# Which of VectorE and GpSimd masks the softmax tiles of a cross-attention layer

## The chip, the cores and the metric

One core of one Trainium2 chip runs the whole program as one launch. The metric is the device time of one execution in microseconds (us). TensorE does the matrix products, VectorE and GpSimd elementwise work, ScalarE the exponentials and copies; the queues of SyncE and ScalarE start transfers. In the rows, PE is TensorE (PEld its weight loads), DVE is VectorE, ACT is ScalarE, POOL is GpSimd.

## The reference, cut to what matters

A decoder of two layers on x (16 batches of 56 tokens, width 128, 16 heads of 8), each layer with cross-attention to a context of 1500 keys per batch and a feed-forward block. The change touches the cross-attention of layer 1 alone:

```python
qh = (q @ Wq.T + bq).reshape(b, s, H, DK).transpose(0, 2, 1, 3)
kh = (k @ Wk.T + bk).reshape(b, -1, H, DK).transpose(0, 2, 1, 3)
vh = (v @ Wv.T + bv).reshape(b, -1, H, DK).transpose(0, 2, 1, 3)
scores = jnp.einsum('bhqd,bhkd->bhqk', qh, kh) / np.sqrt(DK)
scores = jnp.where(mask == 0, jnp.float32(-1000000000.0), scores)
attn = jax.nn.softmax(scores, axis=-1)
x = jnp.einsum('bhqk,bhkd->bqhd', attn, vh)
```

All is float32. The mask has one entry per query and key and is the same for all batches and heads.

## The kernel before, in words

The stages run one after the other: cross-attention of layer 0, feed-forward of layer 0 (self-attention and experts), cross-attention of layer 1, feed-forward of layer 1. In cross-attention the 1500 keys of a batch are 12 tiles of 125 keys. A tile's scores (125 keys by 16 heads by 56 queries) come from four matmuls (`scores`, L540) into one of two PSUM buffers; ScalarE writes the exponentials into SBUF (`exps`, L674), into one of eight slots of `prob`. In layer 1 the mask is applied afterwards, as a product in place: `mask` multiplies two neighbouring tiles of `prob` (125 by 1792 numbers) by the 0/1 table `keep`. "Mask 4" below is the instruction for tiles 4 and 5, and so on; there are six per batch. VectorE does masks 0, 2, 4, 6 and 10 (L846), GpSimd mask 8 (L1025). `products` (L563, "quad" 0, 1, 2) multiplies four masked tiles by the values, 64 matmuls for each quad, and adds them up over the three quads in the PSUM bank `out_bank`.

The 16 batches are a software pipeline. Every engine runs `body(t, u, ...)` for batch b, twelve steps kt = 0 to 11; 14 bodies are in a loop, the last two are written out. At step kt, TensorE issues the scores of tile kt + 4; at steps 8 to 11 these are tiles 0 to 3 of the next batch n = b + 1. It issues quad 0 at step 3, quad 1 at step 7, quad 2 at step 11. Between them it projects the values of n (L489) and, at steps 5 to 7, the keys of batch b + 2 (`keys`, L483). The keys go through ScalarE (`high`, L661), then VectorE (`low`, L764), and after the third piece VectorE's `bound` takes the largest key magnitude (L769) and scales it (L772).

The order of VectorE's work is fixed by the program. In body b: mask 4, `judge` (L798, L800), mask 6, three times `low`, `bound`, mask 10, mask 0 of n, mask 2 of n, `shifts` (L783 to L787), and `finish` of batch b (L853 to L866). `finish` reads `out_bank` with L853 and L856 and then counts up `pv_read`; TensorE waits for that before quad 0 of the next batch, because quad 0 starts to overwrite the bank:

```python
if quad == 0:
    pe.wait_ge(v_done, n * NVC + NVC)
    pe.wait_ge(pv_read, n + 1)
```

GpSimd's queue in body b holds a test of a flag (`exact`) and mask 8 of b, nothing more. Nothing in the program orders GpSimd's instructions against VectorE's, other than through the tiles.

Of the kernel before, what the change touches and what calls it, by code (L numbers as in the profile page):

```python
# [26 lines left out]
KT, NKT = 125, 12  # L27
# [12 lines left out]
QUAD = 4  # L40
NVC = NKT // VC
LAG = 4
NP = 8
POOLED = (8, 9)


VALUES_AT = {0: (0, 1), 1: (2, 3), 2: (4, 5), 4: (6, 7), 10: (8, 9), 11: (10, 11)}
# [27 lines left out]
def program(nc, a, out):  # L75
    ctx = ExitStack()
    with ctx:
# [162 lines left out]
        def cross_attention(L):  # L240
            own = ExitStack()
            with own:
                def s(name):
                    return sem(f"L{L}_{name}", own)

                def t_(name, shape, dt=F32):
                    return sb(f"L{L}_{name}", shape, dt, own)

                masked = L == 1
# [43 lines left out]
                pooled_done = s("pooled_done")  # L293
# [5 lines left out]
                s_done, exp_done, keep_done, pv_done, pv_read, fin = (  # L299
                    s(n) for n in ("s_done", "exp_done", "keep_done", "pv_done", "pv_read", "fin"))  # L300
# [8 lines left out]
                def slot_of(p, kt):  # L309

                    return (NKT * p + kt) % NP

                def batches(eng, body):

                    with eng.Fori(0, B // 2 - 1) as t:
                        body(t, 0, True, True)
                        body(t, 1, True, True)
                    body(B // 2 - 1, 0, True, False)  # L320
                    body(B // 2 - 1, 1, False, False)

                def after(t, u, k):

                    return t * 2 + (u + k), (u + k) % 2, t + (u + k) // 2
# [92 lines left out]
                with nc.Block() as block:  # L418
# [59 lines left out]
                    def _(pe):  # L478
# [66 lines left out]
                        def products(n, p, quad):  # L545

                            if quad == 0:
                                pe.wait_ge(v_done, n * NVC + NVC)
                                pe.wait_ge(pv_read, n + 1)
                            if masked:  # L550
                                pairs = (NKT - len(POOLED)) // 2
                                pe.wait_ge(keep_done, n * pairs + min(QUAD * (quad + 1) // 2, pairs))
                                if QUAD * (quad + 1) > POOLED[0]:
                                    pe.wait_ge(pooled_done, n + 1)
                            else:
                                pe.wait_ge(exp_done, n * NKT + QUAD * (quad + 1))
                            for kt in range(QUAD * quad, QUAD * quad + QUAD):
                                for r in range(2):
                                    for g in range(NG):
                                        h = HG * g + 2 * r  # L560
                                        m = TW if kt == 0 else TM
                                        at = TM * (NTL * kt + 2 * g + r)
                                        last = nc.tensor.matmul(  # L563
                                            out_bank[GD * g:GD * g + m, 2 * S * r:2 * S * r + 2 * S],
                                            v_flat[:, p, at:at + m], prob[:, slot_of(p, kt), h:h + 2, :],
                                            start=kt == 0 and r == 0, stop=kt == NKT - 1,
                                            tile_position=(0, GD * g), skip_group_check=True)
                            if quad == NKT // QUAD - 1:
                                last.then_inc(pv_done, 1)
# [190 lines left out]
                    def _(dve):  # L760
# [81 lines left out]
                        def mask(n, p, kt):  # L842

                            dve.wait_ge(exp_done, n * NKT + (kt + 2))
                            two = prob[:, slot_of(p, kt):slot_of(p, kt) + 2, :, :]
                            nc.vector.tensor_tensor(two, two, keep[:, kt:kt + 2, :].unsqueeze(2)  # L846
                                                    .broadcast_to([KT, 2, H, S]), ALU.mult).then_inc(keep_done, 1)
# [107 lines left out]
                        dve.wait_ge(abs_done, 2)  # L955
                        bound(1, 1)
                        if masked:
                            for kt in range(0, LAG, 2):
                                mask(0, 0, kt)
                            shifts(1)  # L960
                        else:
                            dve.wait_ge(parted, 4)
                            dve.wait_ge(parted_late, 4)

                        def body(t, u, nxt, nxt2):
                            b = t * 2 + u
                            n, p, m = after(t, u, 1)
                            n2, p2, m2 = after(t, u, 2)
                            for kt in range(NKT):
                                if masked and kt % 2 and (kt + LAG) % NKT not in POOLED:  # L970
                                    if kt + LAG < NKT:
                                        mask(b, u, kt + LAG - 1)
                                    elif nxt:
                                        mask(n, p, kt + LAG - 1 - NKT)
                                if not masked and nxt and kt == SHIFTS_AT:
                                    shifts(n)
                                if not masked and nxt and kt == 2:
                                    values(n, p, 0)
                                if not masked and nxt and kt == QUERIES_AT:
                                    queries(n, p)  # L980
                                if not masked and nxt and kt == JUDGE_AT[L]:
                                    values(n, p, 1)
                                if nxt and kt == JUDGE_AT[L]:
                                    judge(n)
                                if nxt2 and LOW_AT[L] <= kt < LOW_AT[L] + NKC:
                                    low(n2, p2, kt - LOW_AT[L])
                                if nxt2 and kt == KMAX_AT[L]:
                                    bound(n2, p2)
                                if nxt and kt == VEXACT_AT[L]:
                                    exact(n, p)  # L990
                            if not masked and nxt:
                                values(n, p, 2)
                            if masked and nxt2:
                                shifts(n2)
                            finish(b)
                        batches(dve, body)


                    @block.gpsimd
                    def _(pool):  # L1000
                        def exact(n):
                            pool.wait_ge(flag_done, n + 1)
                            pool.sem_inc(passed_pool, 1)
                            wide_range = pool.value_load(flag[0:1, 0:1], min_val=0, max_val=1)
                            with pool.If(wide_range > 0):
                                pool.wait_ge(ex_red, n * (2 * NKT + 3) + (2 * NKT + 1))
                                pool.sem_inc(passed_pool, 1)
                                pool.partition_all_reduce(all_max[:, :, :].rearrange("p h s -> p (h s)"),
                                                          run_max[:, :, :].rearrange("p h s -> p (h s)"), 128,
                                                          RMAX).then_inc(ex_red, 1)  # L1010
                            with pool.Else():
                                pool.sem_inc(ex_red, 1)
                        if not masked:

                            for p in range(2):
                                pool.memset(ks[p][96:128, :, :].bitcast(F32), 1.0).then_inc(ks_ones, 1)
                            pool.wait_ge(ks_ones, 2)
                        exact(0)

                        def mask(n, p):  # L1020

                            kt = POOLED[0]
                            pool.wait_ge(exp_done, n * NKT + (kt + 2))
                            two = prob[:, slot_of(p, kt):slot_of(p, kt) + 2, :, :]
                            nc.gpsimd.tensor_tensor(two, two, keep[:, kt:kt + 2, :].unsqueeze(2)  # L1025
                                                    .broadcast_to([KT, 2, H, S]), ALU.mult).then_inc(pooled_done, 1)

                        def body(t, u, nxt, nxt2):
                            if nxt:
                                exact(after(t, u, 1)[0])  # L1030
                            if masked:
                                mask(t * 2 + u, u)
                        batches(pool, body)


# [817 lines left out]
```

## Time and profile before

| | us |
|---|---|
| median of 3 runs | 899.53 |
| lowest, highest | 898.13, 901.15 |
| the profiled execution, its own time | 903.75 |
| its span, first to last instruction | 902.0 |

| engine | busy, share of the span |
|---|---|
| TensorE matmul | 83% |
| VectorE | 66% |
| ScalarE | 60% |
| GpSimd | 13% |

The profiled execution is one run of its own, 4.2 us above the median. Its span leaves out 1.75 us at the ends. Shares are means over stages with different limits; the cross-attention of layer 1 runs from about 538 to 847 us of the span.

### The profile page before, as it was taken

To read this page: it belongs to the slowest core of one execution; us is meant where nothing else is said; L and a number is where in the kernel's file an instruction comes from. 1 tells how busy PE (TensorE), PEld (TensorE's weight loads), DVE (VectorE), ACT (ScalarE), POOL (GpSimd) and SP (SyncE) were. 2 spreads that over 40 slices of the span, in tenths; PEclk is the share of its full clock that TensorE was granted. 3 is DMA by queue.
4 is the path that set the end of the run, shared out by engine and by line. 5 is a ranking of instruction groups with operands and counts; after the bars stand their busy time and mean duration, and the time that the engine had idled before them with its cause. 6 is when DMAs were issued, how large, how long until landed. Compare 5 with 4: busy or idle time off the path is not lost. (4 is left out here: it accounts for less than half of the span.)

```text
span 902.0 us, 26071 instructions
## 1 busy us (share of the span) xinstructions
PE 752.7 (83%) x9891; PEld 583.9 (65%) x9892; DVE 592.3 (66%) x1163; ACT 536.8 (60%) x744; POOL 120.1 (13%) x68
## 2 busy tenths in 40 slices
PE   3788999999999865676999688999999999998624
PEld 1476788778777753355566446777777777777513
DVE  6554455555555334883445586888888888888586
ACT  2775776677667633343322257778877788777122
POOL 5100000000000001910000001111221112211150
PEclk9999999999999996556899889999999999999665
DMA  3787577767875600001011247777567775672000
GB/s 122 158 195 162 137 170 177 195 141 176 190 180 137 137 8 15 1 1 35 19 47 35 75 104 159 170 189 169 137 154 177 187 166 137 162 173 45 1 24 21
DMA packets 34710, 105.66 MB, mean 117 GB/s; under 512 B 11443, under 2 KB 17584, under 8 KB 34664
## 3 DMA queue, kind: packets, MB, share of 16 engines
q1 hardware_dynamic: 29768, 80.46, 40.3%
q10 hardware_dynamic: 4896, 24.58, 8.9%
q8 instruction: 29, 0.48, 0.2%
q14 instruction: 17, 0.14, 0.1%
HBM read 30.59 MB, written 0.46 MB: 34 GB/s over the span
## 5 line engine op out<-in xcount | busy, mean ns | idle before, releaser
L540 PE MATMUL scores_ps<-qs,ks 128*125 128x224 f32 x1536 | 282.0, 310 | 23.0 <-ACT L_prob L674 18.5
L540 PEld LDWEIGHTS scores_ps<-qs,ks 128*125 128x125 f32 x1536 | 201.7, 189 | 88.4 <-issue 43.6
L674 ACT ACTIVATE L_prob<-scores_ps,L_key_bias 125x896 f32<-125x896 f32 x192 | 187.2, 1010 | 79.6 <-PE scores_ps L540 79.6
L674 ACT ACTIVATE L_prob<-scores_ps 125x896 f32<-125x896 f32 x192 | 172.8, 918 | 60.4 <-PE scores_ps L540 60.3
L563 PE MATMUL low_ps<-L_prob,v_sb 125*18 125x112 f32 (+1 forms) x6144 | 169.2, 262 | 15.9 <-DVE L_prob L846 13.3
L846 DVE TENSOR_TENSOR L_prob<-L_prob,keep 125x1792 f32<-125x1792 f32 x80 | 163.2, 2072 | 6.7 <-ACT L_prob L674 5.3
L563 PEld LDWEIGHTS low_ps<-L_prob,v_sb 125*18 125x18 f32 (+1 forms) x6144 | 144.5, 100 | 28.4 <-DVE L_prob L846 16.1
L489 PE MATMUL low_ps<-wvT_sb,ctx_sb 128*125 128x128 f32 x768 | 120.1, 281 | 0.0
L483 PE MATMUL low_ps<-ctx_sb,wkT_sb 128*128 128x500 f32 x192 | 106.2, 645 | 15.5 <-DMA ctx_sb<-ctxT 6.4
L1025 POOL TENSOR_TENSOR L_prob<-L_prob,keep 125x1792 f32<-125x1792 f32 x16 | 64.7, 4042 | 344.4 <-ACT L_prob L674 344.4
L489 PEld LDWEIGHTS low_ps<-wvT_sb,ctx_sb 128*125 128x125 f32 x768 | 98.3, 188 | 11.5 <-issue 11.5
L871 DVE COPY v_sb<-low_ps 125x512 f32<-125x512 f32 x45 | 31.2, 693 | 58.3 <-PE low_ps L489 55.5
L764 DVE SCALAR_TENSOR_TENSOR k_low<-low_ps,k_high 128x500 fp32r<-128x500 f32 x48 | 32.6, 679 | 44.4 <-ACT k_high L663 44.3
L764 DVE SCALAR_TENSOR_TENSOR k_low<-low_ps,bk_sb,k_high 128x500 fp32r<-128x500 f32 x48 | 35.2, 734 | 26.9 <-ACT k_high L661 26.9
L1496 PE MATMUL scores_ps<-hT,moe_w 128*128 128x448 f32 x128 | 52.2, 564 | 0.7 <-PEq L1387 0.7
L769 DVE TENSOR_REDUCE L_kmax<-k_high 128x1 f32<-128x1500 f32 x30 | 51.1, 1705 | 0.0
L483 PEld LDWEIGHTS low_ps<-ctx_sb,wkT_sb 128*128 128x128 f32 x192 | 32.8, 208 | 27.3 <-issue 11.0
L1525 ACT ACTIVATE moe_act_a<-scores_ps 128x448 f32<-128x448 f32 x32 | 17.4, 544 | 51.9 <-PE scores_ps L1496 51.9
L1114 POOL MEMSET sa_future<- 56x56 f32 x1 | 0.1, 143 | 323.5 <-POOLq L171 323.5
L1540 DVE TENSOR_TENSOR moe_hid<-moe_act_a,scores_ps 128x448 f32<-128x448 f32 x32 | 19.9, 621 | 34.2 <-ACT moe_act_a L1525 34.2
L1496 PEld LDWEIGHTS scores_ps<-hT,moe_w 128*128 128x128 f32 x128 | 23.4, 198 | 25.3 <-issue 17.1
L661 ACT ACTIVATE k_high<-low_ps,bk_sb 128x500 fp32r<-128x500 f32 x48 | 32.7, 681 | 9.7 <-PE low_ps L483 9.7
(265 smaller groups left out, 759.2 us busy)
## 6 DMA issues: line engine op xcount, KB each, us to landing
ks<-k_high SPq DMA_DIRECT2D x256, 187.5 KB, 3.9
ctx_sb<-ctxT ACTq DMA_DIRECT2D x32, 750.0 KB, 7.5
ks<-k_low SPq DMA_DIRECT2D x128, 187.5 KB, 7.5
moe_w<-w SPq DMA_DIRECT2D x24, 128.0 KB, 2.2
qs<-L_sh_hi SPq DMA_DIRECT2D x32, 3.5 KB, 5.5
qs<-L_sh_lo SPq DMA_DIRECT2D x32, 3.5 KB, 5.7
x_sb<-x SPq DMA_DIRECT2D x1, 448.0 KB
out<-x_sb SPq DMA_DIRECT2D x1, 448.0 KB
```

The source lines that it names most:

```text
L483: nc.tensor.matmul(banks[c][:, 0:KC], wkT[:, :], ctx_sb[:, p, KC * c:KC * c + KC], start=True, stop=True).then_inc(k_proj, 1)
L489: last = nc.tensor.matmul(banks[c][0:KT, D * j:D * j + D], ctx_sb[:, p, KT * kt:KT * kt + KT], wvT[:, :], start=True, stop=True)
L540: last = nc.tensor.matmul(scores_ps[0:KT, kt % 2, g // 2, GC * (g % 2):GC * (g % 2) + GC], ks[p][:, g, KT * kt:KT * kt + KT], qs[p][:, g, ...
L563: last = nc.tensor.matmul(out_bank[GD * g:GD * g + m, 2 * S * r:2 * S * r + 2 * S], v_flat[:, p, at:at + m], prob[:, slot_of(p, kt), h:h + ...
L661: nc.scalar.activation(dst, src, ACT.Identity, bias=cols["bk1"][:, :]).then_inc(kh_done, 1)
L674: nc.scalar.activation(prob[:, slot_of(p, kt), :, :].rearrange("k (a h) s -> k a (h s)", a=2), scores_ps[0:KT, kt % 2, :, 0:2 * GC], ACT.E ...
L764: nc.vector.scalar_tensor_tensor(k_low[:, p, cc], banks[c][:, 0:KC], cols["bk1"][:, :] if masked else 0.0, k_high[:, p, cc].bitcast(F32), ...
L769: nc.vector.tensor_reduce(kmax[:, :], k_high[:, p, :].bitcast(F32), AX.X, ALU.max, apply_absolute_value=True).then_inc(kmax_done, 1)
L846: nc.vector.tensor_tensor(two, two, keep[:, kt:kt + 2, :].unsqueeze(2) .broadcast_to([KT, 2, H, S]), ALU.mult).then_inc(keep_done, 1)
L871: nc.vector.tensor_copy(v_sb[:, p, VC * c:VC * c + VC, :, 0:TW // 2].rearrange("k t g d -> k (t g) d"), banks[c][0:KT, 0:VC * D].rearrange ...
L1025: nc.gpsimd.tensor_tensor(two, two, keep[:, kt:kt + 2, :].unsqueeze(2) .broadcast_to([KT, 2, H, S]), ALU.mult).then_inc(pooled_done, 1)
L1496: last = nc.tensor.matmul(scores_ps[:, i % 2, k, 0:HALF], w12[:, p, k, 128 * hh:128 * hh + 128], hT[:, HALF * hf:HALF * hf + HALF], start= ...
```

## The change

In layer 1 mask 0 goes from VectorE to GpSimd, which then does masks 0 and 8. VectorE keeps 2, 4, 6 and 10. Before its first body GpSimd masks tiles 0 and 1 of batch 0; in each body it does mask 8 of b and then mask 0 of n. The waits of TensorE's quads follow: quad 0 waits for one VectorE mask and one GpSimd mask, quad 1 for two more of VectorE, quad 2 for the last of each. The order of what stays on VectorE is the same.

```diff
-POOLED = (8, 9)
+POOLED = (0, 8)
+MASKED_BY = {0: (1, 1), 1: (3, 1), 2: (4, 2)}
...
                             if masked:
-                                pairs = (NKT - len(POOLED)) // 2
-                                pe.wait_ge(keep_done, n * pairs + min(QUAD * (quad + 1) // 2, pairs))
-                                if QUAD * (quad + 1) > POOLED[0]:
-                                    pe.wait_ge(pooled_done, n + 1)
+                                kept, pooled = MASKED_BY[quad]
+                                pe.wait_ge(keep_done, n * 4 + kept)
+                                if quad != 1:
+                                    pe.wait_ge(pooled_done, n * 2 + pooled)
...
                         if masked:
-                            for kt in range(0, LAG, 2):
-                                mask(0, 0, kt)
+                            mask(0, 0, 2)
                             shifts(1)
...
-                                if masked and kt % 2 and (kt + LAG) % NKT not in POOLED:
+                                if masked and kt % 2 and (kt + LAG - 1) % NKT not in POOLED:
...
-                        def mask(n, p):
-
-                            kt = POOLED[0]
+                        def mask(n, p, kt):
+
                             pool.wait_ge(exp_done, n * NKT + (kt + 2))
...
+                        if masked:
+                            mask(0, 0, POOLED[0])
+
                         def body(t, u, nxt, nxt2):
                             if nxt:
                                 exact(after(t, u, 1)[0])
                             if masked:
-                                mask(t * 2 + u, u)
+                                mask(t * 2 + u, u, POOLED[1])
+                            if masked and nxt:
+                                mask(after(t, u, 1)[0], 1 - u, POOLED[0])
```

## Rows read from the trace of the kernel before

**Rows 1.** Loop of layer 1: length, busy PE, PEld, DVE, ACT, POOL; clock; DMA.
```profile
563.00:820.00 257.00, 239.31 (x3753) 194.77 (x3751) 226.32 (x290) 204.28 (x302) 52.43 (x13) 1.00 0.71 164
```

**Rows 2.** Waits, 601 to 826 us: sum, times, longest.
```profile
DVE k_low L764 <- ACT k_high L661: 14.7, 22, 0.9
...
PE low_ps L563 <- DVE L_prob L846: 8.6, 12, 0.7
```

**Rows 3.** VectorE in order of time, one period: start, length, [idle before].
```profile
638.63 5.89 DVE L846 TENSOR_TENSOR L_prob<-L_prob,keep 125x1792 f32<-125x1792 f32 x3
...
645.89 0.01 DVE L860 LOAD_MASK_SELECT L_o_tot<-L_o_sum  x1 [0.15 <-DVE L_o_sum L856]
...
649.78 2.01 DVE L846 TENSOR_TENSOR L_prob<-L_prob,keep 125x1792 f32<-125x1792 f32 x1
...
654.66 0.74 DVE L764 SCALAR_TENSOR_TENSOR k_low<-low_ps,bk_sb,k_high 128x500 fp32r<-128x500 f32 x1 [0.63 <-ACT k_high L661]
655.31 1.71 DVE L769 TENSOR_REDUCE L_kmax<-k_high 128x1 f32<-128x1500 f32 x1
...
657.33 2.02 DVE L846 TENSOR_TENSOR L_prob<-L_prob,keep 125x1792 f32<-125x1792 f32 x1
```

**Rows 4.** TensorE in order of time, the same period.
```profile
640.70 1.73 PE L563 MATMUL low_ps<-L_prob,v_sb 125*18 125x112 f32 x64 [0.72 <-DVE L_prob L846]
...
646.39 1.74 PE L563 MATMUL low_ps<-L_prob,v_sb 125*32 125x112 f32 x64
...
648.82 0.70 PE L540 MATMUL scores_ps<-qs,ks 128*125 128x224 f32 x4
```

**Rows 5.** ScalarE in order of time, the same period.
```profile
638.26 2.68 ACT L674 ACTIVATE L_prob<-scores_ps 125x896 f32<-125x896 f32 x3
...
649.55 0.92 ACT L674 ACTIVATE L_prob<-scores_ps 125x896 f32<-125x896 f32 x1 [0.64 <-PE scores_ps L540]
...
653.94 0.69 ACT L661 ACTIVATE k_high<-low_ps,bk_sb 128x500 fp32r<-128x500 f32 x1
```

**Rows 6.** GpSimd in order of time, batches 5 to 15.
```profile
652.41 4.03 POOL L1025 TENSOR_TENSOR L_prob<-L_prob,keep 125x1792 f32<-125x1792 f32 x1 [14.67 <-ACT L_prob L674]
...
802.12 4.03 POOL L1025 TENSOR_TENSOR L_prob<-L_prob,keep 125x1792 f32<-125x1792 f32 x1 [14.67 <-ACT L_prob L674]
820.26 4.00 POOL L1025 TENSOR_TENSOR L_prob<-L_prob,keep 125x1792 f32<-125x1792 f32 x1 [14.11 <-ACT L_prob L674]
837.01 4.24 POOL L1025 TENSOR_TENSOR L_prob<-L_prob,keep 125x1792 f32<-125x1792 f32 x1 [12.75 <-ACT L_prob L674]
```

**Rows 7.** VectorE in order of time, batches 14 and 15.
```profile
822.18 3.96 DVE L846 TENSOR_TENSOR L_prob<-L_prob,keep 125x1792 f32<-125x1792 f32 x1 [2.07 <-ACT L_prob L674]
827.30 3.96 DVE L846 TENSOR_TENSOR L_prob<-L_prob,keep 125x1792 f32<-125x1792 f32 x2 [1.16 <-ACT L_prob L674]
...
833.45 3.95 DVE L846 TENSOR_TENSOR L_prob<-L_prob,keep 125x1792 f32<-125x1792 f32 x2
838.67 4.46 DVE L846 TENSOR_TENSOR L_prob<-L_prob,keep 125x1792 f32<-125x1792 f32 x1 [1.27 <-ACT L_prob L674]
```

**Rows 8.** TensorE in order of time, batches 0 and 1.
```profile
542.33 1.50 PE L540 MATMUL scores_ps<-qs,ks 128*125 128x224 f32 x8 [2.13 <-ACT L_prob L674]
...
554.31 1.11 PE L483 MATMUL low_ps<-ctx_sb,wkT_sb 128*128 128x500 f32 x2 [2.70 <-DMA ctx_sb<-ctxT]
...
574.88 1.08 PE L483 MATMUL low_ps<-ctx_sb,wkT_sb 128*128 128x500 f32 x2 [0.90 <-DMA ctx_sb<-ctxT]
```

**Rows 9.** TensorE in order of time, up to quad 1 of batch 14.
```profile
820.23 0.70 PE L540 MATMUL scores_ps<-qs,ks 128*125 128x224 f32 x4 [0.60 <-ACT L_prob L674]
821.53 2.91 PE L563 MATMUL low_ps<-L_prob,v_sb 125*18 125x112 f32 x64 [0.60 <-issue]
```

**Rows 10.** Two stretches, columns as in rows 1: the granted clock.
```profile
542.00:550.00 8.00, 7.42 (x110) 6.70 (x110) 7.04 (x8) 7.38 (x12) 0.00 (x0) 1.00 0.99 238
822.00:824.00 2.00, 2.00 (x52) 2.00 (x44) 1.82 (x1) 0.14 (x1) 2.00 (x1) 0.50 0.04 8
```

## The prediction

> **What bounds the kernel now.** I read the busy time by stretch first, for what is full; then the waits, for what stops TensorE; then the four engines in order of time through one period, to find the loop that closes; last the two batches at the end, where the engines overlap differently.
>
> In the loop VectorE is busy 226 of 257 us (88%), TensorE 93% at the full clock of 2.4 GHz [rows 1]. That looks like two full engines, and taking 2 us of every 19 from one of them like a gain. The waits say less: TensorE waits for a mask 12 times in 12 batches, never longer than 0.9 us, and VectorE itself waits 22 times for ScalarE's keys [rows 2]. The reader should ask which mask TensorE waits for, and what starts that mask.
>
> GpSimd's mask 8 recurs from 652.41 to 802.12 in 8 periods [rows 6]: a period is 18.71 us. I follow the one that begins at 638.63. Three masks (10, 0, 2) run back to back in 5.89 us, the next mask 10 takes 2.02 alone [rows 3], so each starts (5.89 - 2.02) / 2 = 1.935 after the one before. Mask 10 ends at 640.65; I call that E. Quad 2 starts at 640.70 after 0.72 us of waiting [rows 4]: mask 10 is the one that TensorE waits for. From there:
> - TensorE runs on to quad 0 at 646.39 and the scores of tile 8 at 648.82 [rows 4], E + 8.2.
> - ScalarE was idle for these scores, starts at 649.55 and works through to the third key piece at 653.94 [rows 5].
> - VectorE was idle for that piece (0.63 us), takes it at 654.66, reduces at 655.31, and starts mask 10 at 657.33 [rows 3], E + 16.68. It ends at 659.35, one period after E.
>
> This loop closes without slack, and mask 0 isn't in it. Mask 0 stands behind mask 10; the time it frees on VectorE would end in the waits for ScalarE.
>
> **The change part by part.**
>
> *The VectorE instruction removed.* 16 times 2.02 us. Left alone, mask 2 still needs the exponential of tile 3, which ends at 638.26 + 2.68 = 640.94 [rows 5], E + 0.29, so it could end about E + 2.4 instead of 638.63 + 5.89 = 644.52, E + 3.87. Nothing in the loop above starts sooner by that: gain 0, at most the 0.72 us of quad 2 per batch if mask 10 came sooner, which its key chain excludes.
>
> *The GpSimd instruction added.* 4.03 us [rows 6] in a queue with 14.7 us idle per period. By itself it has room: it could start when tile 1's exponential ends, a third of the way into the three of 2.68 us [rows 5], about 639.15, which is E - 1.5, or E + 17.2 for the period that follows. It would end 4 us later, over 3 us ahead of quad 0.
>
> *What the two engines do to each other.* In the steady loop mask 8 (652.41 to 656.44) overlaps only a key piece and the reduction, which keep their lengths [rows 3, 6]. It never meets a VectorE mask there. At the end it does, three times [rows 6, 7]:
> - Mask 8 of batch 14 ends at 824.26. VectorE's mask begun at 822.18 takes 3.96 instead of 2.02 and ends at 826.14, 1.88 after GpSimd.
> - Mask 8 of batch 15 ends at 841.25. VectorE's mask begun at 838.67 takes 4.46 and ends at 843.13, again 1.88 after.
> - The same mask 8 was begun at 837.01 and took 4.24, while a VectorE mask ran until 833.45 + 3.95 = 837.40. It ends as if it had begun its 4.03 at 837.22, 0.18 before VectorE's recorded end.
>
> So masks of the two engines don't overlap: the second waits for the first.
>
> Now the new mask 0. Its request comes at E + 17.3, when mask 10 has run since E + 16.68: VectorE is first by 0.6 us, and mask 10 isn't delayed. (Both come later by the same amount once the period has grown.) GpSimd gets through at 640.65 - 0.18 = 640.47. Mask 2 becomes ready only at 640.94, so GpSimd is first there. It ends at 644.50, and mask 2 ends 1.88 later at 646.38, instead of 644.52: 1.86 us late, although VectorE has one mask less.
>
> What is late next: `shifts` and `finish` are behind mask 2, and quad 0 waits for `pv_read` from `finish`. VectorE's next instruction after that count begins at 645.89 [rows 3]; with the 0.05 us that quad 2 took after mask 10, TensorE knows at 645.94. Quad 0 started at 646.39 [rows 4], so 0.45 of slack covers part. New start 645.94 + 1.86 = 647.80, stall 1.41 us. Bounds: 1.36 if the count is seen at 645.89, 1.86 if there is no slack at all. I take 1.41. A rule speaks against this change: the Trainium skill, "SBUF — State Buffer", section "Who interferes with whom", has a VectorE instruction with two SBUF inputs and a GpSimd instruction that reads SBUF exclude each other for their whole length, the first to be issued going first. The three overlaps above agree. The page's section "A bandwidth-pool intuition that's wrong (but worth ruling out)" measured about 115 ns at a hand-over, for GpSimd writing descriptors behind a VectorE copy. As an estimate from that page, two such hand-overs between whole instructions would end mask 2 at 646.93 and make the stall 1.96, the sum about 928; the 0.18 and 1.88 of the rows are shorter, and my sum goes by the rows.
>
> Quad 0 is in the loop, ahead of tile 8's scores, so all behind it moves by 1.41: keys, `bound`, mask 10. VectorE's masks 4 and 6 are late by 1.86 too; mask 6 ended at 649.78 + 2.01 = 651.79, now 653.65, E + 13.0. Mask 8 begins when tile 9's exponential is there, 652.41 [rows 6] + 1.41 = 653.82, just behind, so it meets no mask, and it is over by E + 17.2, before the new mask 10 at E + 18.1. The key pieces then come 1.41 later from ScalarE and again set VectorE's pace. The new period is 18.71 + 1.41 = 20.12 us.
>
> *The sum.*
> - Before batch 1: batch 0's masks are late by at most one mask, behind which TensorE waits 2.70 us for the context transfer anyway [rows 8]: 0.
> - Quad 0 of batch 1: the keys behind it waited 0.90 us for a transfer [rows 8], so 0.51 to 1.41 remains. I take 0.7, nearer the low end because the covering wait is on TensorE's own queue.
> - Quad 0 of batches 2 to 13: 12 x 1.41 = 16.9.
> - Batches 14 and 15 have fewer keys. Quad 0 of batch 14 adds 1.41 to the exponentials of batch 15. GpSimd takes mask 0 of batch 15 at 827.30 + 1.41 = 828.71 [rows 7], ends at 832.74, mask 2 at 834.62 instead of 827.30 + 3.96 = 831.26: 3.36 late. Masks 4 and 6 (833.45, 3.95) end at 840.76, mask 8 goes through from 840.58 to 844.61, the last mask 10 ends at 846.49 instead of 843.13. Together 3.4.
>
> 0.7 + 16.9 + 3.4 = 21.0. Against the profiled execution's own 903.75: 924.8. That execution is 4.2 above the median of the runs; on the median I predict 899.53 + 21.0 = 920.5 us.
>
> **The rivals.**
>
> *The two engines' masks don't exclude each other in the loop (no change).* Then the loop is as before, 899.5. Against it: three overlaps, all serial to 0.2 us.
>
> *VectorE's relief counts (faster).* With 88% busy it looks like the bound. If mask 10 came early enough, 0.72 x 13 = 9.4 would go: 890. It decides when mask 10 starts sooner than its key chain, by any amount; that chain has VectorE idle in it [rows 3], which speaks against. "Perfetto Trace Analysis" in the Trainium skill, section "Optimizing Scalar/DVE Operations", says that offloading from a saturated VectorE, even to GpSimd, may make sense, and that their shared port may undo it; the idle waits in rows 2 bear out the second half.
>
> *VectorE's mask 2 goes first.* If GpSimd, held since E + 17.3, needs over 0.5 us to get through, mask 2 is ready and takes the next turn. Then mask 0 ends near 640.65 + 1.7 + 4.03 + 0.5 = 646.9, quad 0 waits about 0.55: 12 x 0.55 = 7, 907.
>
> *GpSimd's mask 0 goes ahead of mask 10.* It needs 0.6 us of drift. Mask 10 then ends about 4.5 us later in each of 13 batches: 958.
>
> *TensorE's clock falls.* After 2.13 us idle [rows 8] the granted clock stayed at 1.00, which is 2.4 GHz; after gaps of 0.60 us ahead of two short pieces of work in a row [rows 9] it was 0.50, 1.2 GHz [rows 10], and quad 1 of batch 14 took 2.91 instead of 1.73 [rows 4, 9]. A gap of 1.41 lies between. With about 1.6 us per fall in 13 batches: 942.
>
> **How the numbers follow.** Forecast (both engines exclude each other, mask 2 late) 0.74; mask 2 first 0.06; clock 0.08; mask 0 first 0.03; no exclusion 0.06; faster 0.03. The likeliest case's own range is 914 to 931: the low end for a tail that costs half and for some batches that dodge, the high end for the longer hand-over and 1.86. To hold 8 in 10 I reach down to mask 2 first: 906 to 931. Slower by over 0.3% (2.7 us, about what runs spread over 898.13 to 901.15 can tell): 0.74 + 0.06 + 0.08 + 0.03 = 0.91. Within 0.3%: 0.06. Faster: 0.03.
>
> **What the profile after would show.** Right: a period near 20.1 us; GpSimd's mask 0 listed at about 5.2 us (4.03 and the wait) and mask 8 at 4.03; one VectorE mask in four near 5.4 us, the others at 2.02; TensorE stopped about 1.4 us ahead of quad 0 by VectorE's L856, and still 0.7 ahead of quad 2; the clock at 2.4 GHz in the loop. Wrong: masks that overlap at full speed; mask 10 as the long one; a period of 18.7; a fallen clock in the loop.

## The result, and the profile after

The changed kernel took 926.82 us (median of 4 runs, 923.69 to 932.54), the one before 900.34 beside it: ratio 1.0295, 95% interval 1.0256 to 1.0333. The forecast was 920.5, 906 to 931. The profiled execution took 923.69 of its own, its span is 921.6. Line numbers after the change are one higher in most places (masks of VectorE L847, of GpSimd L1024, quads L564).

VectorE after the change, one period in order of time (start, length, [idle before]); the rows answer to [rows 3]:

```profile
641.17 2.02 DVE L847 TENSOR_TENSOR L_prob<-L_prob,keep 125x1792 f32<-125x1792 f32 x1
643.52 5.42 DVE L847 TENSOR_TENSOR L_prob<-L_prob,keep 125x1792 f32<-125x1792 f32 x1 [0.32 <-ACT L_prob L675]
...
650.31 0.01 DVE L861 LOAD_MASK_SELECT L_o_tot<-L_o_sum  x1 [0.15 <-DVE L_o_sum L857]
...
661.49 2.02 DVE L847 TENSOR_TENSOR L_prob<-L_prob,keep 125x1792 f32<-125x1792 f32 x1
```

GpSimd after, [rows 6] before; mask 8 is the 4.03 one, mask 0 the longer:

```profile
575.26 4.03 POOL L1024 TENSOR_TENSOR L_prob<-L_prob,keep 125x1792 f32<-125x1792 f32 x1 [9.57 <-ACT L_prob L675]
...
641.80 5.26 POOL L1024 TENSOR_TENSOR L_prob<-L_prob,keep 125x1792 f32<-125x1792 f32 x1 [1.49 <-ACT L_prob L675]
656.57 4.03 POOL L1024 TENSOR_TENSOR L_prob<-L_prob,keep 125x1792 f32<-125x1792 f32 x1 [9.52 <-ACT L_prob L675]
...
737.90 4.03 POOL L1024 TENSOR_TENSOR L_prob<-L_prob,keep 125x1792 f32<-125x1792 f32 x1 [9.52 <-ACT L_prob L675]
...
759.86 4.03 POOL L1024 TENSOR_TENSOR L_prob<-L_prob,keep 125x1792 f32<-125x1792 f32 x1 [11.14 <-ACT L_prob L675]
...
820.83 4.04 POOL L1024 TENSOR_TENSOR L_prob<-L_prob,keep 125x1792 f32<-125x1792 f32 x1 [9.52 <-ACT L_prob L675]
```

TensorE after, quads 2 and 0 of the same period, then quad 0 of a later one, [rows 4] before:

```profile
643.32 1.73 PE L564 MATMUL low_ps<-L_prob,v_sb 125*18 125x112 f32 x64 [0.80 <-DVE L_prob L847]
...
650.55 1.74 PE L564 MATMUL low_ps<-L_prob,v_sb 125*32 125x112 f32 x64 [1.46 <-DVEq L860]
...
752.22 3.18 PE L564 MATMUL low_ps<-L_prob,v_sb 125*32 125x112 f32 x64 [1.47 <-DVEq L860]
```

The waits after, 601 to 826 us, [rows 2] before; then the busy time by stretch (columns as in [rows 1]):

```profile
PE low_ps L564 <- DVEq L860: 16.1, 11, 1.5
DVE k_low L765 <- ACT k_high L662: 12.7, 23, 1.0
...
PE low_ps L564 <- DVE L_prob L847: 8.7, 11, 0.8
```
```profile
581.00:740.00 159.00, 137.14 (x2141) 110.77 (x2144) 140.68 (x157) 116.26 (x174) 72.32 (x16) 1.00 0.65 152
```
```profile
752.00:756.00 4.00, 3.78 (x68) 3.44 (x68) 3.44 (x4) 1.19 (x3) 0.00 (x0) 0.57 0.51 96
```

Mask 10 begins at 641.17 and ends at 643.19. GpSimd's mask 0 asks at 641.80 and lasts 5.26 = 4.03 and a wait. VectorE's mask 2 begins 0.3 us behind mask 10, is held until GpSimd ends at 647.06, and ends at 648.94, 1.88 later. The new wait is L860, the count of `pv_read`: 11 waits, 16.1 us, 1.46 each. The wait ahead of quad 2 is still there (0.80), and so are VectorE's waits for the keys. The period from one mask 10 to the next is 20.32 instead of 18.70.

From the first exponentials of layer 1 to where `finish` of the last batch begins: 305.09 before (541.36 to 846.45), 326.58 after (540.06 to 866.64), 21.5 more. In parts, by GpSimd's mask 8: up to that of batch 1, 1.0 less; its 12 periods to batch 13 went from 802.12 - 577.56 = 224.56 to 820.83 - 575.26 = 245.57, 21.0 more; the rest 1.5 more. In one period (737.90 to 759.86) quad 0 took 3.18 at a granted clock of 0.57, so part of it at the lower level (1.2 GHz): 1.6 us more.

### The profile page after: what moved, and what is told of

The parts are those of the page before. It is cut to its first block and busy times, and to the rows that moved or that the text cites. A ratio compares the mean times of both kernels' runs of the same rounds, so it can differ in the third digit from the quotient of the medians.

```text
span 921.6 us, 26082 instructions
## 1 busy us (share of the span) xinstructions
PE 750.9 (81%) x9891; PEld 582.0 (63%) x9892; DVE 616.5 (67%) x1147; ACT 536.1 (58%) x744; POOL 203.2 (22%) x84
## 5 line engine op out<-in xcount | busy, mean ns | idle before, releaser
L1024 POOL TENSOR_TENSOR L_prob<-L_prob,keep 125x1792 f32<-125x1792 f32 x32 | 147.8, 4619 | 283.2 <-ACT L_prob L675 283.2
L564 PE MATMUL low_ps<-L_prob,v_sb 125*18 125x112 f32 (+1 forms) x6144 | 168.7, 262 | 40.8 <-DVEq L860 22.0
L847 DVE TENSOR_TENSOR L_prob<-L_prob,keep 125x1792 f32<-125x1792 f32 x64 | 186.8, 2919 | 11.7 <-ACT L_prob L675 10.3
L564 PEld LDWEIGHTS low_ps<-L_prob,v_sb 125*18 125x18 f32 (+1 forms) x6144 | 144.4, 99 | 54.2 <-issue 41.6
```

What stands on the lines that cost most here:

```text
L564: last = nc.tensor.matmul(out_bank[GD * g:GD * g + m, 2 * S * r:2 * S * r + 2 * S], v_flat[:, p, at:at + m], prob[:, slot_of(p, kt), h:h + ...
```

## The experiments

"Period" is from mask 8 to mask 8 in the loop, "layer" the stretch just named, both from the profiles. Ratios are to the kernel before, run on the same chip; its median there was 904.5, 904.7 and 904.3 in the three groups. The times expected of edited kernels in the first two groups start from some 900, about 4 too low; ratios and periods are what to compare.

| kernel | median us | ratio, 95% interval | period | layer |
|---|---|---|---|---|
| before | 900.3 to 904.7 | 1 | 18.71 | 305.1 |
| changed, again | 927.1 | 1.0268 (1.0236 to 1.0300) | 20.33 | 327.4 |
| finish first | 907.8 | 1.0034 (1.0007 to 1.0060) | 18.85 | 309.4 |
| no mask 0 | 904.4 | 1.0003 (0.9969 to 1.0037) | 18.72 | 305.5 |
| mask 0 after mask 2 | 919.2 | 1.0197 (1.0156 to 1.0239) | 19.47 | 319.5 |
| GpSimd takes mask 2 | 906.3 | 1.0034 (1.0006 to 1.0063) | 18.82 | 302.0 |
| bound late | 911.9 | 1.0139 (1.0065 to 1.0213) | 19.33 | 309.5 |
| finish first, bound late | 909.8 | 1.0069 (1.0039 to 1.0099) | 18.98, 19.31 | 309.2 |
| GpSimd writes only | 902.8 | 0.9989 (0.9953 to 1.0025) | 18.72 | 305.5 |
| before, split reduction | 891.9 | 0.9874 (0.9842 to 0.9905) | 17.92 | 291.2 |
| finish first, split | 901.8 | 0.9971 (0.9943 to 0.9999) | 18.40, 18.72 (two: 20.56, 22.47) | 305.4 |
| GpSimd mask 2, split | 893.0 | 0.9882 (0.9849 to 0.9914) | 18.05 | 295.1 |
| changed, split | 926.7 | 1.0258 (1.0217 to 1.0299) | 19.5, 21.1 | 324.2 |

**The changed kernel again**, no edit.

> The changed kernel again, nothing edited. By the theory (VectorE's mask 2 is held by GpSimd's mask 0, so pv_read and quad 0 are late) the loop's period is 20.33 us as in its first profile in every batch. That first profile also had one batch longer by 1.6 us, in which the granted clock fell at quad 0, and an own time of 923.7. If clock falls are what spreads its runs from 923.7 to 932.5, runs step up by about 1.6 us for each fall: 922 to 924 for none or one, 932 for some six. If the rival (the fall of the clock is the main cost) were right, runs without falls would be near 900.

Six runs, 924.33 to 930.40. The period was 20.33 in all but one, 21.95. The profiled execution took 930.38 and its layer 327.35, against 923.69 and 326.58 in the first profile: the same number of falls of the granted clock in the loop (one), 0.8 us apart. So the fall does not spread these two; the rest lies ahead of the layer, which began 6.3 later (546.32 against 540.06). Over the profiles of this study the layer's exponentials begin anywhere from 537.70 to 548.03, after stages that no edit touches. The layer is the cleaner measure.

**Finish first.** In the changed kernel, what is ahead of the count runs ahead of mask 2:

```diff
                                     elif nxt:
+                                        if kt == NKT - 1:
+                                            finish(b)
                                         mask(n, p, kt + LAG - 1 - NKT)
...
-                            finish(b)
+                            if not (masked and nxt):
+                                finish(b)
+                            finish_rest(b)
```

> The changed kernel with the first half of finish (the two reads of out_bank and the count of pv_read) put ahead of mask 2 of the next batch on VectorE; masks stay where they are. Theory: mask 2 still takes 5.4 us behind GpSimd's mask 0, but pv_read comes before it, so quad 0 waits for mask 2 alone, about 0.1 us: period 18.8 to 18.9, 902 to 906 us. Rival one (GpSimd's mask 0 is itself too slow for quad 0): mask 0 is untouched, so the period stays 20.3 and the time 924 to 927. Rival two (clock): falls stay as long as quad 0 has its gap; if the gap goes and the period doesn't, the clock was the cause.

VectorE, one period:

```profile
647.33 0.33 DVE L854 TENSOR_SCALAR L_o_other<-low_ps,pair_sel 128x112 f32<-128x112 f32 x1 [1.92 <-PE low_ps L564]
647.70 0.34 DVE L857 SCALAR_TENSOR_TENSOR L_o_sum<-low_ps,pair_sel,L_o_other 128x112 f32<-128x112 f32 x1
648.26 2.89 DVE L847 TENSOR_TENSOR L_prob<-L_prob,keep 125x1792 f32<-125x1792 f32 x1 [0.23 <-DVE L_o_sum L857]
```

Mask 2 is issued later, is still held by mask 0 and ends at 651.15. Yet the period is 18.85: 1.48 of the 1.62 are back. GpSimd's mask 0 was not too slow for quad 0. The median, 907.8, is above the 902 to 906 expected; beside it the kernel before was at 904.5 and not 900.

**No mask 0**, on either engine: the lines that issue it are taken out, quad 0 waits for mask 2 alone.

> The changed kernel with mask 0 left out on both engines: tiles 0 and 1 of each batch stay unmasked, so part of the computation is missing. VectorE has one mask less, GpSimd has only mask 8. Theory: mask 2 is held by nothing and takes 2.02; nothing in the closing loop starts sooner, so the period is 18.7 and the time 898 to 901: the relief of VectorE is worth nothing. Rival (VectorE at 88% busy is a bound): the period falls to 18.0 or below and the time to 890 or less.

Period 18.72, ratio 1.0003; the median (904.4) is above the 898 to 901 expected by as much as the kernel before was above 900. Two microseconds less on VectorE in each of 16 batches moved nothing: the faster rival falls, and the loss isn't the missing relief but what GpSimd does.

**Mask 0 after mask 2.**

```diff
                             pool.wait_ge(exp_done, n * NKT + (kt + 2))
+                            if kt == POOLED[0]:
+                                pool.wait_ge(keep_done, n * 4 + 1)
```

> The changed kernel with one more wait: GpSimd starts mask 0 only when VectorE has done mask 2 of the same batch. The same masks on the same engines in the other order. Theory: mask 2 takes 2.02 and ends near E + 2.4, pv_read is as early as before, mask 0 ends near E + 6.4 and quad 0 waits about 0.7 for it: period 19.4 to 19.5, 909 to 914 us. Rival (the cost is GpSimd's mask 0 being ready late): it is ready 2.5 us later than in the changed kernel, so the period grows beyond 20.3 and the time beyond 927.

GpSimd and TensorE, one period:

```profile
642.33 4.01 POOL L1026 TENSOR_TENSOR L_prob<-L_prob,keep 125x1792 f32<-125x1792 f32 x1 [5.35 <-DVE L_prob L847]
```
```profile
646.39 1.74 PE L564 MATMUL low_ps<-L_prob,v_sb 125*32 125x112 f32 x64 [0.60 <-POOL L_prob L1026]
```

Mask 0 ends later than in the changed kernel, and the period is shorter, 19.47: the order at the turn is what costs. The median (919.2) is above the 909 to 914 expected; the period is as expected. The layer's 319.5 is 14.4 over before, of which the loop's 12 periods hold 12 x 0.76 = 9.1; most of the rest lies in the last two batches, where three quads took 3.19 to 3.21 at granted clocks of 0.50 to 0.57 and in the kernel before two did (2.91, 3.19).

**GpSimd takes mask 2** instead of 0.

```diff
-POOLED = (0, 8)
+POOLED = (2, 8)
...
-                            mask(0, 0, 2)
+                            mask(0, 0, 0)
```

> The changed kernel with GpSimd doing masks 2 and 8 and VectorE 0, 4, 6 and 10. VectorE's mask 0 is ready when mask 10 ends, so VectorE goes through both without a break, and GpSimd's mask 2 begins behind them. Theory: mask 2 on GpSimd runs from about E + 1.8 to E + 5.8, VectorE is free for shifts and finish, pv_read is as early as before, and quad 0 waits about 0.15 for mask 2: period 18.8 to 18.9, 900 to 904. Rival (any second GpSimd mask in that place costs its 4 us): period above 20, 920 or more.

VectorE, then GpSimd:

```profile
640.47 3.95 DVE L847 TENSOR_TENSOR L_prob<-L_prob,keep 125x1792 f32<-125x1792 f32 x2
```
```profile
642.86 5.43 POOL L1024 TENSOR_TENSOR L_prob<-L_prob,keep 125x1792 f32<-125x1792 f32 x1 [3.27 <-ACT L_prob L675]
```

VectorE goes through masks 10 and 0 at full speed; GpSimd waits 1.4 and is still in time. The same number of masks on each engine as in the change costs 0.11 per period, as expected (18.82); the median, 906.3, is above the 900 to 904 expected.

**GpSimd writes only.** Mask 0 left out as above, and in its place in GpSimd's queue, after the same exponential:

```diff
-                                mask(after(t, u, 1)[0], 1 - u, POOLED[0])
+                                pool.wait_ge(exp_done, after(t, u, 1)[0] * NKT + 2)
...
+                                for dead in (scratch[:, :], hT[:, :], y[:, :, :], run_max[:, :, :], all_max[:, :, :]):
+                                    last = pool.memset(dead, 0.0)
+                                last.then_inc(scr, 1)
```

> The changed kernel with GpSimd's mask 0 replaced by five memsets of dead tiles, together 4684 numbers per partition, about 4 us, released by the same exponential. Mask 0 is left out (tiles 0 and 1 stay unmasked). GpSimd is as busy as in the changed kernel, but only writes. If what excludes the two engines is that both read SBUF, mask 2 takes 2.02 and the period is 18.7, 898 to 902. If a busy GpSimd of any kind holds VectorE's masks, mask 2 takes 5.4 and the time is 920 or more.

GpSimd, then VectorE's mask 2:

```profile
626.18 1.02 POOL L1043 MEMSET L_scratch<- 128x1100 f32 x1 [1.69 <-ACT L_prob L677]
627.13 0.84 POOL L1043 MEMSET hT<- 128x896 f32 x1
627.92 0.85 POOL L1043 MEMSET y_sb<- 128x896 f32 x1
628.71 0.85 POOL L1043 MEMSET L_run_max<- 128x896 f32 x1
629.50 0.85 POOL L1043 MEMSET L_all_max<- 128x896 f32 x1
```
```profile
627.73 2.03 DVE L849 TENSOR_TENSOR L_prob<-L_prob,keep 125x1792 f32<-125x1792 f32 x1 [0.33 <-ACT L_prob L677]
```

GpSimd writes from 626.18 to 630.35, mask 2 runs in the middle of it in 2.03. A GpSimd that was busy only with writing did not hold VectorE's mask; one whose mask reads SBUF did.

**Bound late**, in the kernel before and with finish first. One number: `KMAX_AT` of layer 1 from 6 to 8.

> The kernel before (mask 0 on VectorE) with one number changed: VectorE's bound moves from step 6 to step 8, so mask 10 comes straight behind the third key piece. This tests the loop that the forecast rests on, in which the key reduction of 2 us stands between the key pieces and mask 10. Theory: mask 10 ends no later than E + 17.8 (GpSimd's mask 8 holds it until E + 15.8), TensorE's 0.7 to 0.9 us ahead of quad 2 goes, period near 17.9, 887 to 892. Rival (VectorE's sum of work bounds the loop): the order changes nothing, 899 to 901.

> The changed kernel with both edits: the first half of finish ahead of mask 2, and bound behind mask 10. GpSimd's mask 0 then runs while VectorE does bound and the reads of out_bank, which have no two inputs in SBUF. Theory: neither the wait ahead of quad 2 nor the one ahead of quad 0 is left, period near 17.9, 887 to 893, the same as with bound late alone. Rival (mask 0 on GpSimd costs in every order): 905 or more.

Both missed. TensorE in the kernel before with bound late, then VectorE and TensorE with both edits:

```profile
645.84 1.74 PE L563 MATMUL low_ps<-L_prob,v_sb 125*32 125x112 f32 x64 [1.34 <-DVEq L859]
```
```profile
642.00 1.70 DVE L770 TENSOR_REDUCE L_kmax<-k_high 128x1 f32<-128x1500 f32 x1
643.86 2.14 DVE L773 TENSOR_SCALAR L_bound_in<-L_q_abs,L_kmax 128x56 f32 x1 [0.15 <-DVE L_kmax L770]
```
```profile
646.05 0.27 PE L499 MATMUL low_ps<-L_bound_in,headsel 128*16 128x56 f32 x2 [0.61 <-DVE L_bound_in L773]
```

The wait ahead of quad 2 did go. But bound now stood ahead of masks 0 and 2 and `finish`, and quad 0 waited 1.34 for `pv_read`: the place of the change's own stall, reached by another way. With both edits GpSimd's mask 0 held the scaling of the key bound as well, 2.14 instead of 0.25, and TensorE waited 0.61 for it and 0.34 for mask 2. I had moved 2 us behind mask 10 without asking what stands behind them.

**The reduction split.** The keys' largest magnitude is taken by pieces while VectorE waits for ScalarE; bound combines three numbers:

```diff
...
                                     low(n2, p2, kt - LOW_AT[L])
+                                    if masked:
+                                        largest(n2, p2, kt - LOW_AT[L])
...
-                            nc.vector.tensor_reduce(kmax[:, :], k_high[:, p, :].bitcast(F32), AX.X, ALU.max,
-                                                    apply_absolute_value=True).then_inc(kmax_done, 1)
+                            if masked:
+                                dve.wait_ge(kmax_some, n * NKC + NKC)
+                                nc.vector.tensor_reduce(kmax[:, :], kmax_parts[:, :], AX.X,
+                                                        ALU.max).then_inc(kmax_done, 1)
...
```

> The kernel before, with the key reduction of layer 1 split: the largest magnitude of each 500-key piece is taken right behind its low, while VectorE waits for ScalarE's next piece, and bound only combines three numbers. The loop that the forecast rests on has the whole reduction (1.71 us) between the third piece and mask 10. Theory: mask 10 starts 0.8 us sooner, TensorE's wait ahead of quad 2 (0.72) goes, period 18.0, about 10 us less than before (ratio 0.987 to 0.991). Rival (the sum of VectorE's work bounds the loop): three reductions and one more instruction cost as much as they save, ratio 1.00 or more.

> The changed kernel with the first half of finish ahead of mask 2 and the split key reduction. Theory: mask 10 0.8 us sooner lets GpSimd's mask 0 through sooner by as much, mask 2 ends just as TensorE comes to quad 0, both waits are gone: period 18.0 to 18.1, ratio to before 0.987 to 0.992. Rival (the masks of both engines together fill the time that they share): period 18.5 or more.

> GpSimd with masks 2 and 8 and the split key reduction. Theory: as the one before, without moving finish: period 18.0 to 18.1, ratio 0.987 to 0.992. Rival: GpSimd's mask 2 becomes the wait ahead of quad 0, period 18.4 or more.

> The changed kernel with the split key reduction alone, finish left behind mask 2. Theory: the wait ahead of quad 2 goes, but mask 2 stays behind GpSimd's mask 0 and quad 0 behind pv_read, so about 1.4 us are still lost there: period 19.3 to 19.5, ratio to before 1.005 to 1.015. Rival (a sooner mask 10 is what the changed kernel lacked): period 18.0.

VectorE in the kernel before with the split; VectorE with finish first and the split; TensorE in the changed kernel with the split:

```profile
649.15 0.66 DVE L769 TENSOR_REDUCE L_kmax_parts<-k_high 128x1 f32<-128x500 f32 x1
649.85 0.16 DVE L776 TENSOR_REDUCE L_kmax<-L_kmax_parts 128x1 f32<-128x3 f32 x1
...
650.32 5.99 DVE L856 TENSOR_TENSOR L_prob<-L_prob,keep 125x1792 f32<-125x1792 f32 x3
```
```profile
643.51 0.34 DVE L864 TENSOR_SCALAR L_o_other<-low_ps,pair_sel 128x112 f32<-128x112 f32 x1 [1.92 <-PE low_ps L564]
```
```profile
647.39 2.88 PE L564 MATMUL low_ps<-L_prob,v_sb 125*32 125x112 f32 x64 [1.47 <-DVEq L870]
```

Before with the split: mask 10 starts 1.2 behind the start of the last reduction instead of 2.0, TensorE no longer waits ahead of quad 2, the period is 17.92, the ratio 0.9874, as expected. It beats both kernels, and it does so with more instructions on VectorE, not fewer. With finish first the split missed: 18.40 and 18.72 in turn instead of 18.0 to 18.1, ratio 0.9971 instead of 0.987 to 0.992. VectorE stands idle for quad 2 in each period, 1.92 in most; that this is the reason isn't shown by a run. Two periods near the start took 20.56 and 22.47: TensorE waited 2.56 and 2.15 there for a context transfer, at a mean granted clock of 0.66; this is some 6 us of the layer's 305.4. GpSimd on mask 2 with the split gives 18.05, no gain over VectorE alone. The changed kernel with the split comes to 19.5 where the clock holds, as expected; but in 6 of 12 periods of its profile it was 21.0 to 21.2, in the one shown with quad 0 at 2.88, and the ratio, 1.0258, misses its range by about that: six falls at 1.6 are 9.6 us, 1% of the time.

## Why the prediction was right, and where its sizes were off

*The loop.* Right. Mask 10 paces TensorE, mask 0 does not; leaving mask 0 out changed the period by 0.01.

*The exclusion.* Right in place and size: mask 0 at 5.26 (forecast about 5.2), mask 2 at 5.42 (5.4), the end of mask 2 at E + 5.75 (5.73). VectorE was first at mask 10, GpSimd first at mask 2, as worked out from E + 16.68 and E + 17.3.

*What is late next.* Right: `pv_read`, then quad 0; finish first shows it, by taking the stall away with mask 2 still held. The term that was too small is the 1.41. The forecast let TensorE know 0.05 us after the row at E + 7.1, as after a mask; in the loop quad 0 began 0.24 after that row (650.31 to 650.55). So 1.62 per period instead of 1.41, and 12 periods cost 19.4 instead of 16.9. What makes up the 0.24 stays open. It isn't the count alone: with bound late in the kernel before quad 0 began 0.14 after the same row (645.70 to 645.84), and at each of the last two batches of the changed kernel with it. VectorE and TensorE in batch 15:

```profile
852.98 0.01 DVE L861 LOAD_MASK_SELECT L_o_tot<-L_o_sum  x1 [0.15 <-DVE L_o_sum L857]
```
```profile
852.98 1.74 PE L564 MATMUL low_ps<-L_prob,v_sb 125*32 125x112 f32 x64 [1.60 <-DVEq L860]
```

What differs in the programs is the waits that TensorE has behind the one for `pv_read`: two in the changed kernel, one in the kernel before, and in the last two batches, which are written out, they wait for constants and not for numbers computed from the loop's counter. No run tested whether that is the reason.

*The clock* was a rival for every batch (942). In the loop of the changed kernel it fell in one of 12 periods in each of the two profiles, 1.6 us each: a small part of that rival came true on top of the forecast. What decides between one in 12 and the six of the changed kernel with the split, at the same gap of 1.47, stays open.

*The start and the end.* Both terms missed. Batch 1: forecast 0.7 more, measured 1.0 less up to its mask 8. The context transfer ahead of the keys in batch 0's body was waited for 1.15 instead of 2.70, the 0.90 of the next body was gone, and behind the first wait the granted clock was 1.00 (552 to 556) where it had been 0.53 (555.50 to 558.50 before). Batches 14 and 15: forecast 3.4, measured 1.5. TensorE in them after the change, then before:

```profile
841.62 1.73 PE L564 MATMUL low_ps<-L_prob,v_sb 125*18 125x112 f32 x64 [0.60 <-issue]
...
864.13 2.46 PE L564 MATMUL low_ps<-L_prob,v_sb 125*18 125x112 f32 x64 [3.98 <-DVE L_prob L847]
```
```profile
843.19 3.19 PE L563 MATMUL low_ps<-L_prob,v_sb 125*18 125x112 f32 x64 [3.85 <-DVE L_prob L846]
```

Quad 1 of batch 14 took 1.73 instead of the 2.91 of [rows 9], behind the same gap of 0.60, and the last quad 2 took 2.46 instead of 3.19: 1.18 and 0.73, together the 1.9 that the forecast has too much: it took the long times of [rows 7] and [rows 9] over as they stood. It is luck that the sum came out so near: 1.7 and 1.9 too much here, 2.5 too little in the stall and 1.6 in the fall of the clock, 21.0 forecast and 21.5 in the layer.

*Two readings.* The longest wait of TensorE for a mask in [rows 2] is 0.7; the 0.9 belongs to the row on VectorE's keys. And the idle waits there show that VectorE waits for ScalarE, not that the two engines hold each other; that shows in mask 2's 5.42.

*The whole.* The medians differ by 26.5, in the second comparison by 22.6; both intervals hold 2.7 to 3.0%. The profiles, single executions, put 21.5 and 22.3 (327.4 against 305.1) into the layer. No profile shows where the medians' difference beyond that lies; it isn't explained here.

## What to carry to other kernels

In this kernel moving a mask between VectorE and GpSimd moved it between two engines that take turns at masks: look for what the other engine has ready at that moment, and who is queued behind it. A count that releases a bank should not stand behind an instruction that can be held. And a busy engine isn't a bound: before relieving it, follow the loop that closes and shorten that; here a split reduction in an idle gap gave 1.3% where 2 us of relief per batch gave nothing.

## What the runs showed of the hardware

The exclusion did not come from GpSimd being busy: five memsets (4.2 us), which only write, left VectorE's two-input mask at 2.03, a two-input mask of GpSimd stretched it to 5.42. The Trainium skill, "SBUF — State Buffer", section "Who interferes with whom", says that such a VectorE instruction contends with a GpSimd instruction that reads SBUF and not with one that only writes it; the runs agree. The same section of the Trainium skill says that `tensor_scalar` can enter a mode that takes both ports and so contend with GpSimd. The run agrees: the scaling of the key bound, 128 by 56 numbers from SBUF to SBUF, took 2.14 beside GpSimd's mask 0 and 0.25 otherwise, while the key reduction kept its 1.70.
